# Two node stages of a graph network: another order of each engine's turn, and other slot counts

### Which function is being tuned?

```python
h = relu(layernorm(x)); x = x + attention(h, edges)   # softmax over all edges, summed by source, then @ Wo.T + bo
h = relu(layernorm(x)); x = x + gat(h, edges)         # feat = h @ W.T; softmax by target, summed by target
h = relu(layernorm(x)); x = x + mlp(h, edge means, u) # three linear + relu + batch norm over all nodes
h = relu(layernorm(x)); x = x + (concat([h, mean over edges of h[col]]) @ W.T + b)
```

### Which lines change?

The phases of each engine are listed in another order, with other lags: the newest group comes first in a step, the oldest last. On the DMA queue loads stand ahead of stores. In `after_mlp` each buffer gets its own number of slots (B = 6 for loads, XS = 5, HS = 3, OS = 10, FS = 4 instead of 4 for all), and x3 + b3 is written straight into `own_part`, where the product is added in place, so that the buffer `x3b` is gone. The arithmetic is the same.

```diff
--- before.py
+++ after.py
@@ -1431,7 +1431,7 @@
             def store_feat(g):
                 sp.wait_ge(f_ready, g + 1)
                 sp.dma_start(f_rows[:, g * Q4 * FEAT:(g + 1) * Q4 * FEAT], feat[:, g % B, :, :].rearrange("p q c -> p (q c)")).then_inc(f_put[g % B], 16)
-            in_turn(GROUPS, (8, store_feat), (5, store_x1), (0, load))
+            in_turn(GROUPS, (0, load), (5, store_x1), (10, store_feat))
             for s in range(B):
                 sp.wait_ge(x1_put[s], 16 * len(range(s, GROUPS, B)))
                 sp.wait_ge(f_put[s], 16 * len(range(s, GROUPS, B)))
@@ -1449,7 +1449,7 @@
                 if g >= B:
                     pool.wait_ge(h_ps, g - B + 1)
                 norm.apply(pool, g, hid[:, g % B, :, :], x1[:, g % B, :, :], hid_ready)
-            in_turn(GROUPS, (2, apply), (0, bias))
+            in_turn(GROUPS, (0, bias), (4, apply))
 
         @block.tensor
         def _(pe):
@@ -1481,7 +1481,7 @@
                     ins = nc.tensor.matmul(ps_f[:, g % D, q // 2, (q % 2) * QW:(q % 2) * QW + C + 2 * H1], hidt[:, g % D, q * P:(q + 1) * P],
                                            c["wfeat"][:, :], start=True, stop=True)
                 ins.then_inc(f_ps, 1)
-            in_turn(GROUPS, (4, features), (3, turn_hidden), (1, output), (0, turn_sums))
+            in_turn(GROUPS, (0, turn_sums), (1, output), (5, turn_hidden), (6, features))
 
         @block.vector
         def _(dve):
@@ -1495,7 +1495,7 @@
                 nc.vector.tensor_tensor(x1[:, s, :, :], tiles4(ps_y[:, :]), x[:, s, :, :], ALU.add).then_inc(x1_ready, 1)
                 dve.wait_ge(x1_ready, g + 1)
                 norm.stats(dve, g, x1[:, s, :, :])
-            in_turn(GROUPS, (1, lambda g: norm.factors(dve, g)), (0, residual))
+            in_turn(GROUPS, (1, residual), (3, lambda g: norm.factors(dve, g)))
 
         @block.scalar
         def _(act):
@@ -1520,7 +1520,7 @@
                 nc.scalar.activation(feat[:, s, :, :].rearrange("p (b h) c -> p b h c", h=2), two[:, :, :, 0:FEAT], ACT.Copy)
                 nc.scalar.activation(node_er[:, g * Q4 * H1:(g + 1) * Q4 * H1].rearrange("p (b h c) -> p b h c", b=2, h=2),
                                      two[:, :, :, FEAT:FEAT + H1], ACT.Copy).then_inc(f_ready, 1)
-            in_turn(GROUPS, (4, take), (3, relu), (1, lambda g: norm.root(act, g)), (0, copy_sums))
+            in_turn(GROUPS, (0, copy_sums), (2, lambda g: norm.root(act, g)), (5, relu), (6, take))
 
 
 def gather_features(nc, c, t, plan, el, er, node_er):
@@ -2159,12 +2159,13 @@
 
     with ExitStack() as ctx:
         k_ = Kit(nc, "n5", ctx)
-        B, D = 4, 2
-        norm = Norm4(nc, k_, c, B)
+        B, XS, HS, OS, FS, D = 6, 5, 3, 10, 4, 2
+        norm = Norm4(nc, k_, c, XS)
         z, y, hidt = k_.sb("z", [P, B, Q4 * P]), k_.sb("y", [P, D, Q4 * P]), k_.sb("hidt", [P, D, Q4 * P])
-        x2, x3, x3b, hid, own_part, far_part = (k_.sb(n, [P, B, Q4, C]) for n in ("x2", "x3", "x3b", "hid", "own_part", "far_part"))
+        x2, x3, hid, own_part, far_part = (k_.sb(n, [P, slots, Q4, C]) for n, slots in (
+            ("x2", B), ("x3", XS), ("hid", HS), ("own_part", OS), ("far_part", FS)))
         ps, ps_h, ps_o = k_.ps("ps", [P, D, 512]), k_.ps("ps_h", [P, D, 512]), k_.ps("ps_o", [P, D, 2, 512])
-        z_got, x_got, own_put, far_put = (k_.sems(n, B) for n in ("z_got", "x_got", "own_put", "far_put"))
+        z_got, x_got, own_put, far_put = (k_.sems(n, slots) for n, slots in (("z_got", B), ("x_got", B), ("own_put", OS), ("far_put", FS)))
         y_ready, turned, x3_ready, biased, hid_ready, h_ps, hidt_ready, o_ps, own_ready, far_ready = (
             k_.sem(n) for n in ("y_ready", "turned", "x3_ready", "biased", "hid_ready", "h_ps", "hidt_ready", "o_ps", "own_ready", "far_ready"))
         x_rows, own_rows, far_rows = node_rows(t["x2"], C), node_rows(t["T"], C), node_rows(t["P3"], C)
@@ -2183,15 +2184,16 @@
                 sp.dma_start(x2[:, s, :, :].rearrange("p q c -> p (q c)"), x_rows[:, g * Q4 * C:(g + 1) * Q4 * C]).then_inc(x_got[s], 16)
 
             def store(g):
-                s, at = g % B, slice(g * Q4 * C, (g + 1) * Q4 * C)
+                at = slice(g * Q4 * C, (g + 1) * Q4 * C)
                 sp.wait_ge(own_ready, g + 1)
-                sp.dma_start(own_rows[:, at], own_part[:, s, :, :].rearrange("p q c -> p (q c)")).then_inc(own_put[s], 16)
+                sp.dma_start(own_rows[:, at], own_part[:, g % OS, :, :].rearrange("p q c -> p (q c)")).then_inc(own_put[g % OS], 16)
                 sp.wait_ge(far_ready, g + 1)
-                sp.dma_start(far_rows[:, at], far_part[:, s, :, :].rearrange("p q c -> p (q c)")).then_inc(far_put[s], 16)
-            in_turn(GROUPS, (8, store), (0, load))
-            for s in range(B):
-                sp.wait_ge(own_put[s], 16 * len(range(s, GROUPS, B)))
-                sp.wait_ge(far_put[s], 16 * len(range(s, GROUPS, B)))
+                sp.dma_start(far_rows[:, at], far_part[:, g % FS, :, :].rearrange("p q c -> p (q c)")).then_inc(far_put[g % FS], 16)
+            in_turn(GROUPS, (0, load), (11, store))
+            for s in range(OS):
+                sp.wait_ge(own_put[s], 16 * len(range(s, GROUPS, OS)))
+            for s in range(FS):
+                sp.wait_ge(far_put[s], 16 * len(range(s, GROUPS, FS)))
 
         @block.scalar
         def _(act):
@@ -2210,13 +2212,13 @@
                 nc.scalar.activation(hidt[:, g % D, :], ps_h[:, g % D, :], ACT.Relu).then_inc(hidt_ready, 1)
 
             def take_far(g):
-                s = g % B
+                s = g % FS
                 act.wait_ge(own_ready, g + 1)
-                if g >= B:
-                    act.wait_ge(far_put[s], 16 * (g // B))
+                if g >= FS:
+                    act.wait_ge(far_put[s], 16 * (g // FS))
                 nc.scalar.activation(far_part[:, s, :, :].rearrange("p (b h) c -> p b h c", h=2),
                                      ps_o[:, g % D, :, :].rearrange("p b (h c) -> p b h c", h=2)[:, :, :, C:2 * C], ACT.Copy).then_inc(far_ready, 1)
-            in_turn(GROUPS, (6, take_far), (4, relu), (1, lambda g: norm.root(act, g)), (0, normalise))
+            in_turn(GROUPS, (0, normalise), (2, lambda g: norm.root(act, g)), (5, relu), (6, take_far))
 
         @block.tensor
         def _(pe):
@@ -2232,7 +2234,7 @@
                 pe.wait_ge(hid_ready, g + 1)
                 if g >= D:
                     pe.wait_ge(hidt_ready, g - D + 1)
-                turn4(nc, c, ps_h[:, g % D, :], hid[:, g % B, :, :]).then_inc(h_ps, 1)
+                turn4(nc, c, ps_h[:, g % D, :], hid[:, g % HS, :, :]).then_inc(h_ps, 1)
 
             def linear(g):
                 pe.wait_ge(hidt_ready, g + 1)
@@ -2242,46 +2244,43 @@
                     ins = nc.tensor.matmul(ps_o[:, g % D, q // 2, (q % 2) * 2 * C:(q % 2 + 1) * 2 * C], hidt[:, g % D, q * P:(q + 1) * P],
                                            c["w3"][:, :], start=True, stop=True)
                 ins.then_inc(o_ps, 1)
-            in_turn(GROUPS, (5, linear), (4, turn_hidden), (1, turn))
+            in_turn(GROUPS, (0, turn), (5, turn_hidden), (6, linear))
 
         @block.vector
         def _(dve):
             def residual(g):
-                s = g % B
-                dve.wait_ge(x_got[s], 16 * (g // B + 1))
+                s = g % XS
+                dve.wait_ge(x_got[g % B], 16 * (g // B + 1))
                 dve.wait_ge(turned, g + 1)
-                if g >= B:
-                    dve.wait_ge(biased, g - B + 1)
-                    dve.wait_ge(hid_ready, g - B + 1)
-                nc.vector.tensor_tensor(x3[:, s, :, :], tiles4(ps[:, g % D, :]), x2[:, s, :, :], ALU.add).then_inc(x3_ready, 1)
+                if g >= XS:
+                    dve.wait_ge(biased, g - XS + 1)
+                    dve.wait_ge(hid_ready, g - XS + 1)
+                nc.vector.tensor_tensor(x3[:, s, :, :], tiles4(ps[:, g % D, :]), x2[:, g % B, :, :], ALU.add).then_inc(x3_ready, 1)
                 dve.wait_ge(x3_ready, g + 1)
                 norm.stats(dve, g, x3[:, s, :, :])
 
             def own_rows_(g):
-                s = g % B
                 dve.wait_ge(biased, g + 1)
                 dve.wait_ge(o_ps, g + 1)
-                if g >= B:
-                    dve.wait_ge(own_put[s], 16 * (g // B))
-                nc.vector.tensor_tensor(own_part[:, s, :, :].rearrange("p (b h) c -> p b h c", h=2),
-                                        ps_o[:, g % D, :, :].rearrange("p b (h c) -> p b h c", h=2)[:, :, :, 0:C],
-                                        x3b[:, s, :, :].rearrange("p (b h) c -> p b h c", h=2), ALU.add).then_inc(own_ready, 1)
-            in_turn(GROUPS, (4, own_rows_), (1, lambda g: norm.factors(dve, g)), (0, residual))
+                mine = own_part[:, g % OS, :, :].rearrange("p (b h) c -> p b h c", h=2)
+                nc.vector.tensor_tensor(mine, ps_o[:, g % D, :, :].rearrange("p b (h c) -> p b h c", h=2)[:, :, :, 0:C], mine, ALU.add).then_inc(own_ready, 1)
```

(18 more changed lines are left out.)

### Where does the old version spend its time?

The page is one execution under the profiler, slowest core; times in us unless marked ns, Lnnn a source line. Parts: engine busy times, 40 slices in busy tenths (PEclk is TensorE's granted clock), DMA queues, the critical chain, the costliest instruction groups (busy, mean ns, idle before and its releaser), DMA issues. The chain is left out here.

```text
span 4680.2 us, 69592 instructions
## 1 busy us (share of the span) xinstructions
PE 3239.2 (69%) x15619; PEld 2586.0 (55%) x15620; DVE 2550.2 (54%) x7636; ACT 1810.6 (39%) x4057; POOL 2698.6 (58%) x3428
## 2 busy tenths in 40 slices
PE   0125666666663998777799981777888868766666
PEld 0112333355552887666799981765444356655555
DVE  6965666544444443555455558555776667742222
ACT  0003444354442665444200000434556645544443
POOL 0006777677774333777677761435882067767776
PEclk6557999887766999999755555989999989986666
DMA  8906999988883998788433331876667867764554
GB/s 214 246 18 208 294 292 296 286 273 252 252 254 120 302 300 276 251 258 256 149 105 106 106 92 68 275 247 194 202 202 234 284 206 240 240 210 149 153 150 119
DMA packets 699639, 980.03 MB, mean 209 GB/s; under 512 B 76345, under 2 KB 396559, under 8 KB 697374
## 3 DMA queue, kind: packets, MB, share of 16 engines
q1 hardware_dynamic: 474566, 533.22, 36.7%
q10 hardware_dynamic: 153832, 260.30, 17.3%
q0 software_dynamic: 70976, 183.89, 14.1%
HBM read 541.25 MB, written 435.87 MB: 209 GB/s over the span
## 5 line engine op out<-in xcount | busy, mean ns | idle before, releaser
L1383 POOL TENSOR_SCALAR n_hid<-n_x,n_rs,n_nb 128x128 f32<-128x128 f32 x1176 | 514.2, 454 | 252.6 <-DVE n_nb L1375 252.4
L2342 POOL DMA_INDIRECT l_m<-all_P,l_pay x391 | 390.7, 999 | 124.8 <-issue 92.1
L796 PE MATMUL l_ps<-l_m,l_hot 128*128 x1568 | 332.5, 388 | 177.9 <-DVEq L781 141.9
L1570 POOL DMA_INDIRECT gf_f<-all_feat,gf_pay x392 | 381.0, 972 | 123.5 <-issue 119.2
L937 POOL DMA_INDIRECT n_ea<-all_ea_by_edge,n_idx x392 | 372.9, 951 | 133.4 <-issue 119.1
L1058 POOL DMA_INDIRECT sc_kv<-all_kv,sc_pay x392 | 376.6, 961 | 120.1 <-issue 118.8
L1119 PE MATMUL sc_ps<-sc_q,sc_hot_t 128*128 x1568 | 318.4, 378 | 182.8 <-ACTq L1099 182.8
L959 PE MATMUL n_ps_o<-all_wall,n_hidt 128*128 128x400 f32 (+1 forms) x782 | 334.1, 570 | 157.5 <-DVE n_o L977 157.5
L796 PEld LDWEIGHTS l_ps<-l_m,l_hot 128*128 128x128 f32 x1568 | 296.4, 285 | 214.6 <-issue 214.1
L1119 PEld LDWEIGHTS sc_ps<-sc_q,sc_hot_t 128*128 128x128 f32 x1568 | 289.6, 273 | 212.1 <-issue 207.2
L1622 PEld LDWEIGHTS gf_ps_e<-att_node_er,gf_hot_t 128*128 128x128 f32 x1568 | 356.6, 332 | 0.0
(11 more groups left out here) (386 smaller groups left out, 7157.8 us busy)
## 6 DMA issues: line engine op xcount, KB each, us to landing
all_kv<-n_o SPq DMA_DIRECT2D x130, 396.0 KB, 3.5
all_sums<-bs_y ACTq DMA_DIRECT2D x98, 514.0 KB, 4.0
n_x<-all_x SPq DMA_DIRECT2D x196, 256.0 KB, 3.5
mlp_z<-all_turned SPq DMA_DIRECT2D x108, 256.0 KB, 4.4
all_turned<-mlp_y ACTq DMA_DIRECT2D x108, 256.0 KB, 3.9
sc_q<-all_q SPq DMA_DIRECT2D x98, 272.0 KB, 4.4
all_q<-n_o SPq DMA_DIRECT2D x130, 204.0 KB, 4.2
all_feat<-n_feat SPq DMA_DIRECT2D x98, 264.0 KB, 2.5
```

The source lines that it names most:

```text
L796: nc.tensor.matmul(ps[:, bass.ds(node, width)], hot[:, h, q, :], flat[:, bass.ds(tile, width)], start=False, stop=True, skip_group_check=T ...
L1383: ins = self.nc.gpsimd.tensor_scalar(out[:, q, :], x[:, q, :], self.rs[:, s, q:q + 1], self.nb[:, s, q:q + 1], ALU.mult, ALU.add)
L1570: pool.indirect_dma_start(f[:, g % SLOTS, q, :], None, t["feat"], bass.IndirectOffsetOnAxis(ap=pay[:, e:e + 1].bitcast(U32), axis=0)).then ...
L2342: pool.indirect_dma_start(m[:, e % RING, :], None, t["P3"], bass.IndirectOffsetOnAxis(ap=pay[:, e:e + 1].bitcast(U32), axis=0)).then_inc(g ...
```

### How long did it take before?

| what | before |
| --- | --- |
| time, median of 3 runs | 4680.24 us (4676.29 to 4683.86) |
| profiled execution: its own time | 4682.59 us |
| profiled execution: span | 4680.2 us |
| busy share TensorE / VectorE / ScalarE / GpSimd | 69 / 54 / 39 / 58% |
| `after_attention`: first to last start of bias (98 groups) | 1865.2 to 2266.5 us, 4.14 us a group |
| `after_mlp`: first to last start of bias (98 groups) | 3761.5 to 4138.0 us, 3.88 us a group |

### Faster or slower?

The edit cost 3.1% of the run time.

| what | after |
| --- | --- |
| time, median of 4 runs | 4820.95 us (4820.01 to 4825.89) |
| against before (4678.26 us, 4 runs) | ratio 1.0306, 95% interval 1.0293 to 1.0319; 142.7 us slower |
| profiled execution: its own time | 4821.75 us |
| profiled execution: span | 4820.0 us |
| busy share TensorE / VectorE / ScalarE / GpSimd | 69 / 54 / 38 / 56% |

A forecast was written before the change was run, and what follows sets the result against it. The prediction took both stages to be bound by a loop through in-order engines, not by a full engine. It summed 4680 - 53 + 115 = 4742, with a little for the clock 4748 us, range 4710 to 4820.

The forecast's parts named there:

- The loop at full clock: Behind the MLP: linear matmuls, own_rows, take_far, normalise and both turns run in series, 5.05 us a group against 3.88, 115 us lost.
- the order of the instructions makes the loop: Behind the MLP: the longer loop comes from instruction order, not from a buffer, so more slots don't help.
- With a little for the clock: Behind the MLP: 2 us wait gaps on TensorE could lower its granted clock; raises the sum from 4742 to 4748 us.
- Behind the attention, 53 us won: Stage behind the attention: a group falls from 4.14 to 3.6 us, saving 0.54 x 98 = 53 us.
- the next limit is the DMA: Behind the attention, once the loop opens: DMA 0.82 busy in a 4.14 us group, so a floor of 3.4 us.
- ScalarE's loop: Behind the attention: copying the next group's sums waits for this group's root; the new order opens this, ending most of 133.1 us waiting.
- The rival: Behind the MLP: the loop doesn't close, 3.4 us a group, 47 us saved, kernel near 4580 us; chance of faster 0.08.

### Why was the prediction right in direction and too small in size?

The main cause of the slowdown is the new order of ScalarE's turn behind the MLP. take_far of group s - 6 waits for the last work that TensorE and VectorE do in step s, and normalise of group s + 1, which their next step needs, stands behind it. The stage went from 3.88 to 6.25 us a group and lost 230 us: 99 us by this loop as it runs at full clock, and 131 us by the lower clock that came with TensorE's gap in the loop. Giving take_far one step more lag, with nothing else changed, brought the stage to 2.95 us a group and the kernel from 4820.95 to 4489.02 us.

- **The loop at full clock, forecast 5.05 us a group and 115 us lost: right, with some luck.** With ten transposes of a constant put into TensorE's gap, so that its clock stayed at 1.00, a round took 5.04 us, and 4.90 us over the stage, which makes 1.02 x 97 = 99 us. (The forecast's terms, as it lists them, add up to 5.03.) That the order of the instructions makes the loop, and not the slots, was right too: with take_far one step later and the same slots it is gone. But the prediction had found one way of the loop only, that through TensorE's order: with linear put first on TensorE the stage still took 4.98 us a group and the kernel 4698.15 us, because own_rows stands last on VectorE too, behind the residual that waits for the turn. At full clock it was this second way that set the round: own_rows had to wait for the linear matmuls in only 5 of 94 groups. The two ways are nearly equally long, and that is why the forecast number came out.
- **"With a little for the clock", 6 us: this step failed, and it is the one that matters most.** TensorE stood 2.18 us in every group of 6.7 us, and its granted clock was 0.74 to 0.83 over most of the stage, a mixture of its two levels (1.2 and 2.4 GHz), where before, with a gap of 0.45 us ahead of the turn, it was 1.00. A linear matmul's median went from 379 to 631 ns. The linear matmuls lie on the loop, so the clock lengthened each round: 6.25 against 4.90 us with the gap filled is 131 us, and the two kernels' times differ by 138.7 us. The prediction named the gap and its risk, but put only 6 us into the sum and gave no working for it, though TensorE's matmuls lie on the loop that it had found. The Trainium skill, "TensorE: Matmul & The Clock Gate", section "What's actually happening", says that a hardware block sets the clock by how busy the engine has been recently, and gives two states. The medians of 379 and 631 ns fit two states, though their ratio is 1.66 and not 2.
- **Behind the attention, 53 us won: the step that failed is "the next limit is the DMA", with a floor of 3.4 us a group.** The stage went to 3.14 us a group and won 97 us; with this half of the change alone the kernel took 4581.4 us. That the order opens ScalarE's loop was right: its wait for the statistics fell from 133.1 us in 240 to 15.6 us in 160. The floor had been scaled from a busy share of 0.82 at 256 GB/s, but the queues moved 334 GB/s there afterwards, at a share of 1.04, and in the 160 us from 1960 to 2120 no engine's wait is put down to a DMA. What fills these 160 us is GpSimd: 151.51 us of work and 8.7 us of waiting for n_nb, the last of VectorE's factors. Its work was 2.99 us a group already before (173.27 / 240 x 4.14). That GpSimd sets the pace now is read from the trace; no run tested it.
- **The rival, a stage near 3.4 us and 4580 us:** it did not come, because the loop does close. But it was right about what lies below the loop, and even too careful: once open, with take_far one step later, the stage takes 2.95 us.

The sum was 4680 - 53 + 115 + 6 = 4748 us. With the measured terms it is 4680 - 97 + 99 + 131 = 4813 us, and the measured time is 4820.95 us. What is left, 8 us, is mostly the longer end of `after_mlp` (5.5 us) and was not followed further.

### What carries over to other kernels?

When phases are listed by lag, check for every engine whether an old group's phase that waits for another engine's last work stands just ahead of a new group's phase that this other engine needs first. Such a pair puts the phases of a group in series by the order alone; slots don't change that order, and here one step more lag for the old phase undid it. Go through all engines, since a second one may close the same loop. If TensorE stands still within a loop on which its matmuls lie, price the loop also at its lower clock.

### What did the runs show of the hardware that was not expected?

Behind the attention a tiny VectorE instruction became long: n_nb (128x4) took 162 ns on average before and 1046 ns after. The timeline of the changed kernel shows what runs beside it:

```profile
2100.39 1.27 POOL L1446 TENSOR_TENSOR n_x<-n_x,all_bo 128x512 f32<-128x512 f32 x1
...
2100.52 1.17 DVE L1375 SCALAR_TENSOR_TENSOR n_nb<-n_mv,n_rs 128x4 f32<-128x4 f32 x1
...
2101.86 1.75 POOL L1383 TENSOR_SCALAR n_hid<-n_x,n_rs,n_nb 128x128 f32<-128x128 f32 x4 [0.20 <-DVE n_nb L1375]
```

GpSimd's bias runs from 2100.39 to 2101.66, and n_nb, started at 2100.52, ends at 2101.69, just after it; GpSimd's apply, which needs n_nb, starts only at 2101.86. In 84 of the 98 groups n_nb starts during the bias, and it ends 0.01 to 0.03 us after it. Behind the MLP it meets other neighbours, in the changed kernel (first two lines) and with take_far one step later (last two):

```profile
3956.57 1.75 POOL L1383 TENSOR_SCALAR n_hid<-n_x,n_rs,n_nb 128x128 f32<-128x128 f32 x4
3956.65 0.19 DVE L1375 SCALAR_TENSOR_TENSOR n_nb<-n_mv,n_rs 128x4 f32<-128x4 f32 x1
...
3849.92 1.27 POOL L2276 TENSOR_TENSOR n_own_part<-n_x,all_b 128x512 f32<-128x512 f32 x1
3850.95 0.35 DVE L1375 SCALAR_TENSOR_TENSOR n_nb<-n_mv,n_rs 128x4 f32<-128x4 f32 x1
```

Beside apply it takes 0.19 us; started 0.24 us before the bias ends (3851.19), it takes 0.35 us. So its length follows what is left of the bias. The Trainium skill, "SBUF — State Buffer", section "Who interferes with whom", says that a VectorE instruction with two inputs in SBUF contends with a GpSimd instruction that reads SBUF. n_nb has two such inputs, n_mv and n_rs, and beside the bias the trace agrees; beside apply, which reads SBUF too, it does not: 0.19 us there, against 0.16 us alone.

GpSimd thus delays itself a little: apply waits 0.20 us for an n_nb that GpSimd's own bias held up, and a group takes 3.19 us (2100.39 to the next bias at 2103.58). Where n_nb starts during apply instead, as in four groups in a row from 1995.76 to 2004.68, it takes 0.16 to 0.35 us and a group takes 8.92 / 3 = 2.97 us. No run was made to move n_nb off the bias in the whole stage, so what that would win is not shown.
